# Last pair of chunks in a two-layer Strassen-type channel product: which engine copies, which adds, and which adds of the residual go by DMA

**Trace summary.** The page is one execution under the profiler, slowest core; times in us unless marked ns, Lnnn a source line. Parts: engine busy times, 40 slices in busy tenths (PEclk is TensorE's granted clock), DMA queues, the critical chain, the costliest instruction groups (busy, mean ns, idle before and its releaser), DMA issues.

```text
span 360.7 us, 4794 instructions; the slowest of 8 cores (359.4 to 360.7 us)
## 1 busy us (share of the span) xinstructions
PE 351.9 (98%) x1536; PEld 288.6 (80%) x1536; DVE 322.7 (89%) x571; ACT 249.5 (69%) x400; POOL 121.1 (34%) x119
## 2 busy tenths in 40 slices
PE   8989999899999999999999999999999999999995
PEld 6877788688888888888888888888788888888883
DVE  1699897899999999999758999999999989898975
ACT  2568859467468743555335678889898989897965
POOL 0030715000003992005795333033333324151420
PEclk9999999999999999999999999999999999999999
DMA  7999999200000003000000005759998999999998
GB/s 167 329 327 281 308 315 295 70 7 2 1 2 0 0 2 118 0 3 1 0 2 0 0 0 55 177 91 243 223 238 209 225 233 206 242 198 258 186 244 301
DMA packets 27160, 50.12 MB, mean 139 GB/s; under 512 B 2688, under 2 KB 2944, under 8 KB 27136
## 3 DMA queue, kind: packets, MB, share of 16 engines
q1 hardware_dynamic: 19360, 35.66, 30.2%
q0 software_dynamic: 7776, 14.16, 23.8%
HBM read 18.88 MB, written 17.83 MB: 102 GB/s over the span
## 4 chain that ended last, share of the span: by engine, by line
PE 79%; SPq 12%; DMA 4%; DVE 3%; issue 1%; ACT 0%; DVEq 0%
PE acc L653 27%; PE acc L655 26%; PE acc L654 26%; SPq L482 12%; DMA ring<-x 4%; DVE input_stats L950 1%; SPq L488 1%; DVE x_parts L1090 1%; DVE ring L1097 0%; ACT x_parts L693 0%; ACT acc L759 0%; DVE per_channel L985 0%; DVE ring L1370 0%; DVEq L144 0%; DVE w_lo L1018 0%
## 5 line engine op out<-in xcount | busy, mean ns | idle before, releaser
L653 PE MATMUL acc<-x_parts,w_lo 128*128 128x512 f32 x344 | 134.3, 390 | 3.1 <-DVE w_lo L1018 2.9
L654 PE MATMUL acc<-x_parts,w_hi 128*128 128x512 f32 x344 | 133.9, 389 | 0.0
L655 PE MATMUL acc<-x_parts,w_hi 128*128 128x512 f32 x344 | 133.9, 389 | 0.0
L653 PEld LDWEIGHTS acc<-x_parts,w_lo 128*128 128x128 f32 x344 | 64.5, 188 | 18.3 <-DVE x_parts L1090 4.1
L693 ACT ACTIVATE x_parts<-ring,moments 128x512 fp32r<-128x512 f32 x63 | 43.6, 717 | 51.5 <-PE acc L655 32.3
L655 PEld LDWEIGHTS acc<-x_parts,w_hi 128*128 128x128 f32 x344 | 64.6, 188 | 13.6
L654 PEld LDWEIGHTS acc<-x_parts,w_hi 128*128 128x128 f32 x344 | 64.6, 188 | 13.2
L1090 DVE SCALAR_TENSOR_TENSOR x_parts<-ring,moments,x_parts 128x512 fp32r<-128x512 f32 x72 | 63.6, 910 | 6.5 <-ACT x_parts L693 4.9
L618 POOL DMA_DIRECT2D ring<-ring x50 | 43.6, 902 | 74.9 <-ACT ring L759 66.3
L958 DVE BATCH_NORM_STATS2 sum_stats<-ring 128x6 f32<-128x512 f32 x64 | 40.6, 681 | 3.9 <-POOL ring L541 3.9
L653 PE MATMUL acc<-x_parts,shared_w 128*128 128x512 f32 x112 | 43.7, 390 | 0.0
(11 more groups left out here) (92 smaller groups left out, 473.8 us busy)
## 6 DMA issues: line engine op xcount, KB each, us to landing
ring<-x SPq DMA_DIRECT2D x64, 256.0 KB, 11.8
out<-ring SPq DMA_DIRECT2D x26, 512.0 KB, 4.4
ring<-ring POOLq DMA_DIRECT2D x50, 256.0 KB, 5.1
w_raw<-w SPq DMA_DIRECT2D x8, 256.0 KB, 12.0
out<-ring SPq DMA_DIRECT2D x2, 1024.0 KB, 5.2
out<-ring POOLq DMA_DIRECT2D x4, 256.0 KB, 5.6
out<-ring SPq DMA_DIRECT2D x3, 256.0 KB, 2.9
out<-ring SPq DMA_DIRECT2D x2, 128.0 KB, 2.4
```

Of the source, the lines that this page charges most:

```text
L653: pe.matmul(bank, w_of(u, k, o, 1), x_hi(s), start=opens(u, k), stop=False, skip_group_check=resumes(u, k))
L654: pe.matmul(bank, w_of(u, k, o, 0), x_lo(s), start=False, stop=False, skip_group_check=resumes(u, k))
L655: pe.matmul(bank, w_of(u, k, o, 0), x_hi(s), start=False, stop=closes(u, k), skip_group_check=resumes(u, k)).then_inc(steps_done, 1)
```

**Old kernel.**

| what | value |
|---|---|
| median time, three runs | 361.45 us |
| profiled execution: its time, its span | 362.54 us, 360.7 us |
| PE, VectorE, ScalarE, GpSimd busy, share of the span | 98%, 89%, 69%, 34% |
| chain that ended last: PE, SyncE's queue, DMA, VectorE | 79%, 12%, 4%, 3% |
| DMA in 354 to 356 us and in 356 to 358 us | 379 and 375 GB/s, busy share 1.01 and 1.03 |
| DMA in 358 to 360.7 us | 217 GB/s, busy share 0.61 |
| accumulating transfers issued in 335 to 361 us, issue to landing | 3.6 to 6.9 us |
| last two stores (128 KB each), issue to landing | 2.3 to 2.5 us |
| last two stores: first and last start of the issue | 357.5 and 358.0 us |
| SyncE's last wait, for the stores to land | 1.8 us |

**Reference program.**

```python
def _gn(v, G=32, eps=1e-5):
    g = v.reshape(B_, H_, W_, G, C_ // G)
    m = mean(g, axis=(1, 2, 4)); s = var(g, axis=(1, 2, 4))
    return ((g - m) / sqrt(s + eps)).reshape(v.shape)

# x: (8, 64, 128, 512) float32, W0 and W1: (512, 512)
x = x + tanh(_gn(x) @ W0 + b0)
x = x + tanh(_gn(x) @ W1 + b1)
```

**Change tried.** In the last pair ScalarE copies t1 alone (into `third_sum`) in place of the running sums after t2 and after t3. VectorE forms u4 and c22 by adding that copy to the running bank itself; so the matmuls of t3 and of t4 now wait for VectorE's sum (`combined`), where they waited for ScalarE's copy. The first two outputs of unit 30 leave `SUMMED_BY_DMA`: VectorE adds them. The output order at the end becomes (31,2), (31,3), (30,2).

```diff
 SUMMED_BY_DMA = [(u, o) for u in range(CHUNKS + 2, UNITS) if u in SHARED or u - 1 in SHARED for o in range(KT)
-                 if u < LAST or (u == LAST and o < 2)]
+                 if u < LAST]
+KEPT_LAST = ("x11", "t1")
 # taken(): what a matmul that reopens the running bank waits for
+            if u == LAST and name in ("t3", "t4"):
+                return combined, combine_count(u, {"t3": "u4", "t4": "c22"}[name], o)
 # sum_of()
-                    "t3": third_sum[:, o], "c22": third_sum[:, o]}[name]
+                    "t1": third_sum[:, o], "t3": third_sum[:, o], "c22": third_sum[:, o]}[name]
 # SyncE
-            for u, o in ((LAST + 1, 2), (LAST, 2), (LAST + 1, 3)):
+            for u, o in ((LAST + 1, 2), (LAST + 1, 3), (LAST, 2)):
 # ScalarE, last pair
-            highs_at(n + 10, n + 14)
-            keep_product(u, "t2", 0)
-            keep_product(u, "t2", 1)
+            high_at(n + 10)
+            keep_product(u, "t1", 0)
+            high_at(n + 11)
+            keep_product(u, "t1", 1)
+            highs_at(n + 12, n + 14)
             squash_each((u + 1, 0), (u + 1, 1))
-            keep_product(u, "t3", 0)
-            keep_product(u, "t3", 1)
-            squash_each((u + 1, 2), (u, 2), (u + 1, 3))
+            squash_each((u + 1, 2), (u + 1, 3), (u, 2))
 # VectorE, combine()
+                if u == LAST and name in ("u4", "c22"):
+                    product, kept = ("t2" if name == "u4" else "t3"), "t1"
+                    dve.wait_ge(product_kept, keep_count(u, kept, o))
 # VectorE, last pair
             add(u + 1, 0)
+            combine(u, "c22", 0)
             add(u + 1, 1)
-            combine(u, "c22", 0)
             combine(u, "c22", 1)
-            add_each((u + 1, 2), (u, 2), (u + 1, 3))
+            add_each((u + 1, 2), (u + 1, 3), (u, 2))
```

More of the change, by code:

```diff
@@ L126, in preact_conv_stack @@
         at = next((n for n, output in enumerate(outputs) if output[0] > u), len(outputs))
-        outputs[at:at] = [(u, 0), (u, 1), (u + 1, 0), (u + 1, 1), (u + 1, 2), (u, 2), (u + 1, 3), (u, 3)] if u == LAST else [(u, 0), (u, 1), (u, 2), (u + 1, 2), (u, 3), (u + 1, 3), (u + 1, 0), (u + 1, 1)]
+        outputs[at:at] = [(u, 0), (u, 1), (u + 1, 0), (u + 1, 1), (u + 1, 2), (u + 1, 3), (u, 2), (u, 3)] if u == LAST else [(u, 0), (u, 1), (u, 2), (u + 1, 2), (u, 3), (u + 1, 3), (u + 1, 0), (u + 1, 1)]
     output_count = {output: n + 1 for n, output in enumerate(outputs)}
@@ L382, in keep_count @@
         def keep_count(u, name, o):
-            return 2 * len(KEPT) * pair(u) + 2 * KEPT.index(name) + o + 1
+            return 2 * len(KEPT) * pair(u) + 2 * (KEPT_LAST if u == LAST else KEPT).index(name) + o + 1
         def combine_count(u, name, o):
@@ L726, in keep_product @@
                     before = SHARED[pair(u) - 1]
-                    act.wait_ge(*read_out(*{"x11": (before, o), "t2": (before + 1, o), "t3": (before + 1, 2 + o)}[name]))
+                    act.wait_ge(*read_out(*{"x11": (before, o), "t2": (before + 1, o), "t1": (before + 1, 2 + o), "t3": (before + 1, 2 + o)}[name]))
                 elif name != "t3":
@@ L1069, in combine @@
             def combine(u, name, o):
-                if u == LAST and name == "c12":
+                if u == LAST and name in ("u4", "c22"):
+                    product, kept = ("t2" if name == "u4" else "t3"), "t1"
+                    dve.wait_ge(product_kept, keep_count(u, kept, o))
+                elif u == LAST and name == "c12":
                     product, kept = "x22", "u4"
@@ L1074, in combine @@
                 else:
-                    product, kept = {"c11": ("x21", "x11"), "c22": ("t1", "t3"), "c12": ("x22", "t2"), "u4": ("t1", "t2")}[name]
+                    product, kept = {"c11": ("x21", "x11"), "c22": ("t1", "t3"), "c12": ("x22", "t2")}[name]
                     dve.wait_ge(product_kept, keep_count(u, kept, o))
```

**Outcome.** Change in run time: -0.31%.

The changed kernel took 360.73 us (median of 22 runs, 360.06 to 361.88), the kernel before 361.61 us (median of 22). The ratio is 0.9969, with a 95% interval of 0.9956 to 0.9983, that is 0.6 to 1.6 us less. The forecast was 361.0 us, between 360.4 and 361.6.

The account below looks back on a forecast made before the run. TensorE was taken to bound the kernel until its last matmul, with only some 4.3 us behind it; -0.15 us (VectorE), -0.3 us (DMA) and 0 (added work) gave about 361.0 us, 8 in 10 between 360.4 and 361.6.

Parts of the forecast that it names:

- the two terms: At the kernel's end: VectorE's earlier half adds, -0.15 us, and the last store's shorter DMA queue, -0.3 us.
- the landing of the last store: DMA engines at the end: the last 128 KB find a shorter queue and land in about 2.2 us instead of 2.5.
- How much earlier the 512 KB leave: Store of c11, issued just ahead of 354 us after waiting for accumulating transfers: can go some 4 us earlier.
- VectorE's chain: Last half adds: first starts at about 356.9 us, second at 357.28 us; last store issued 0.1 to 0.2 us earlier.
- What was added: Before t3: two VectorE adds of 0.69 us and less ScalarE work, both in slack, so 0 us.
- The slack: t4's new wait for c22 on each block: the sum is done about 0.4 us before t4 starts.
- The way to the other side: VectorE late with c22 by the add ahead of it; t4 starts 0.5 us late on both blocks: 362.0 us.

**Why the prediction was right in its time, and which terms were off.**

**The main cause.** The change pays by a shorter queue of stores at the end. 512 KB of output (c11, the first two outputs of unit 30) used to wait for two accumulating transfers and left, with all the stores behind them, in one stretch with the DMA engines saturated (358 to 383 GB/s wherever their share was 1.0 over 2 us); the last 128 KB stood at its end. With VectorE making these two sums, the 512 KB are issued 6.2 to 6.9 us ahead of the last output's tanh (taken in two halves) and not 3.1 to 3.4 us ahead. The stretch from the start of that tanh to the end of the span fell by 1.10 us in the median core: the last store is issued 0.23 us earlier and lands in 1.9 us and not in 2.75 us. Shown both ways: with the two sums alone moved to VectorE in the kernel before, this stretch fell from 4.77 to 4.07 us; with the changed kernel's store of c11 alone issued late again it rose from 3.67 to 5.17 us, and the span of the median core was 359.35 us against 358.90 us of the kernel before on that chip. Since no accumulating transfer of these outputs was left in that last run, it is the late store and not the transfers' own traffic that costs the time.

**The forecast time.** 361.0 us was forecast, 360.73 us measured. The direction and the place were as forecast, and so was which of the two terms is the larger. The size wasn't: 0.45 us less was forecast, and 0.8 us (between medians) to 1.1 us (by the ratio) came, about twice as much. The range of 360.4 to 361.6 us held the time before, 361.45 us, too, so the time alone says little about the mechanism; the experiments do.

**The term that was mis-sized: the landing of the last store.** It was forecast to fall from 2.5 to about 2.2 us, by 0.3 us. The step that failed is that the 2.5 us was read on the slowest core alone. There the two last stores took 2.5 and 2.3 us, on the other cores 2.4 to 3.3 us, and the whole stretch from the last tanh to the end was 4.28 us on that core but 4.77 us in the median one. That core was 0.8 to 1.7 us behind the other seven when the last tanh began, and its stretch was the shortest of the eight. After the change the last store lands in 1.8 to 2.0 us on every core. So the stretch shrank by 0.6 us from slowest core to slowest core in the two profiles, near the 0.45 us of the forecast's sum, but by 1.10 us in the median core, and the span of the median core by 0.98 us over many executions. The time fell by 0.6 to 1.6 us (the interval of the ratio), too wide to tell 0.6 from 1.1 us.

**How much earlier the 512 KB leave.** Some 4 us was forecast, from an issue "just ahead of 354 us". On the slowest core the store of c11 was issued at 353.1 us, and against the last tanh it leaves about 3.1 us earlier in the median core.

**VectorE's chain.** The last output's residual is added in two halves. Forecast: the first half add no longer waits behind full adds, and the last store is issued 0.1 to 0.2 us earlier. The prediction took 357.02 us for the start of the last half add; it is that of the first, and the last began at 357.36 us, 0.08 us after its tanh had ended at 357.28 us, so there was less to gain than it said. Measured: the first half add starts 0.51 us behind the start of that tanh (before 0.58 us), and the last store is issued 1.33 us behind it (before 1.57 us). Of this, the last half add gives only 0.04 us (it ends 1.30 us behind the tanh's start, before 1.34 us). The rest comes from SyncE, whose issues had queued: the issue of the first of the last two stores began at 1.07 us and took 0.45 us, and now begins at 0.96 us and takes 0.33 us. Taken as the prediction took it, as a gain of its own, this term was wrong: with the new sums and the new order alone, accumulating transfers kept, the stretch to the end fell by 0.07 us only, since the stores were issued 0.2 us earlier into a full queue. The two parts aren't a sum. Alone they give 0.70 and 0.07 us, together 1.10 us. This fits that the earlier issue, also of the three 256 KB stores (the first of them 1.33 us ahead of the tanh instead of 0.76 us), counts only once the queue is short; no run takes the remaining 0.3 us apart.

**What was added.** Two more adds of 0.68 us on VectorE and TensorE's new wait for VectorE's sums cost nothing, as forecast. The slack between VectorE's last sum on each block and the matmuls of TensorE's last product that wait for it was put at about 0.4 us and is 0.40 us.

**The way to the other side** (VectorE late with its sums, so that TensorE's last product starts 0.5 us late, for 362.0 us) didn't happen: TensorE runs without a pause to its last matmul.

**What a store costs when the queue is short.** The Trainium skill, DMA: Bandwidth & Descriptors, section on the anatomy of one DMA, gives a transfer a fixed part of about 2.0 us and a variable part of bytes / 436e9; the page's fit is for the queue that GpSimd issues. By it a lone store of 128 KB takes an estimated 2.3 us. The trace of the changed kernel has 1.8 to 2.0 us for its last store, issued by SyncE with a short queue, less than the estimate, and that of the kernel before up to 3.3 us with a full one, so here the measurement decides. That a landing has a fixed and a sized part agrees with the changed kernel: 128 KB in 1.8 to 2.0 us, 256 KB in 2.2 to 2.5 us, and the 512 KB of unit 31's first two outputs, with little ahead of them, in 2.9 to 3.1 us.

**What to carry to other kernels.**

- Ahead of the last store, count the bytes that are still to leave and divide by the saturated rate of the trace. When the DMA share is 1.0 from the last stores back to some late large one, look whether that one can be released sooner, here by an engine's add of 0.68 us in place of an accumulating transfer of 3.6 to 6.9 us. Issuing the last stores 0.23 us earlier into the full queue brought 0.07 us here.
- Size a term of the tail on all cores, not on the slowest: the one that is late for a reason far ahead can have the shortest tail. Two profiled spans can differ by more (2.4 us) than the kernels do (about 1 us); measure from an event near the change.

**What the runs showed of the hardware that was not expected.**

- A late core drained its stores faster: in the kernel before, core 0, 1.4 us behind the median core when the last tanh began, had a last wait of 1.8 us against 2.3 us in the median core and up to 2.8 us. With the new sums and order but the accumulating transfers kept, it was again the late core (core 4, 1.8 us behind) that had 1.9 us against 2.3 us. With the store of c11 issued late, cores 0 and 2, at least 0.7 us behind the other six, had 1.8 us against 2.2 to 2.6 us. In the changed kernel, with a short queue, all eight cores had 1.4 to 1.5 us. Whether the other cores' finished stores make room for it wasn't tested.
- With all eight cores storing, one core's DMA engines at a share of 1.0 moved 358 to 388 GB/s over 2 us, before, after and with the late store alike.
- A share of 1.0 doesn't mean that rate while accumulating transfers run: on core 0 of the kernel before, 342 to 344 us had a share of 1.09 at 180 GB/s. Over that whole execution the accumulating transfers (14.16 MB) held the DMA engines for 23.8% of the span, the loads and stores of SyncE (35.66 MB) for 30.2%: twice as long for each MB.
- The issue of a store takes longer behind a full queue: a 256 KB store took SyncE 0.33 to 0.34 us in the changed kernel, and 0.49 to 0.92 us with the store of c11 issued late.
